# Adjacency built in superslots of two chunks instead of four

### What does this kernel compute?

```python
edge_index = jnp.stack([src, dst])
h = jnp.maximum(_layernorm(x, axis=-1), 0.0)
x = x + _L0_gnn_ref(h, edge_index, edge_attr_64, ...)   # transformer conv, 3 layers
h = jnp.maximum(_layernorm(x, axis=-1), 0.0)
x = x + _L1_gnn_ref(h, src, dst)                        # 10 steps of propagation
h = jnp.maximum(_layernorm(x, axis=-1), 0.0)
x = x + _L2_gnn_ref(h, edge_attr_32, ...)
h = jnp.maximum(_layernorm(x, axis=-1), 0.0)
x = x + _L3_gnn_ref(h, src, dst, ...)                   # attention over dst

# the step of _L1 that reads the adjacency
for _ in range(K):
    msg = h[edge_src] * norm[edge_src]
    agg = jax.ops.segment_sum(msg, edge_dst, num_segments=n)
    h = (1.0 - ALPHA) * (agg * norm) + ALPHA * feat_0
```

### What does the change do?

A superslot holds 2 chunks in place of 4 (`G4`), still for one window of 16 destinations; there are 595 superslots (5 sets of 119). The low part of chunk 0 is written by GpSimd; that of chunk 1 by VectorE in odd superslots and by ScalarE in even ones. The low parts have 4 buffers in place of 3, and the registers are loaded for 17 superslots at a time in place of 22. Tables of the setup phase are laid out for 5 sets of superslots in place of 4, with 10 indirect gathers in place of 8. The diff, cut to its core:

```diff
--- before.py
+++ after.py
-G4 = 4
+G4 = 2
 NG4 = NC // G4
 WIN = 16
 NW4 = NP // WIN
-T4 = NG4 + NW4
-Q4 = T4 // 4
+NQ = 5
+Q4 = -(-(NG4 + NW4) // NQ)
+T4 = NQ * Q4
+IW = 640
...
-                    for w in range(4):
+                    for w in range(NQ):
                         pool.indirect_dma_start(
                             out=to[0:Q4, w], out_offset=None, in_=fr.rearrange("(g e) -> g e", e=G4 * P),
                             in_offset=bass.IndirectOffsetOnAxis(ap=GI4[0:Q4, w:w + 1], axis=0)).then_inc(rec4, 16)
...
@@ -996,65 +1009,74 @@
 
         LOF = A(0, T4, G4)
         OHK = [A(6410 + 200 * k, NB, WIN, dt=bf16) for k in range(8)]
-        OHL = [al[:, 256 * k:256 * (k + 1)].bitcast(bf16).rearrange("p (a b) -> p a b", b=P) for k in range(3)]
+        OHL = [al[:, 128 * k:128 * (k + 1)].bitcast(bf16).rearrange("p (a b) -> p a b", b=P) for k in range(4)]
         WPS = [ps[:, 512 * k:512 * k + NB * WIN].rearrange("p (a b) -> p a b", b=WIN) for k in range(4)]
-        with phase(nc, "lof key lo sq lo2 used mm fl") as (block, s):
+        ROW4 = 17
+        with phase(nc, "lof key lo sq lo2 lo3 used mm fl") as (block, s):
             @block.gpsimd
             def _(pool):
+                pool.wait_ge(s["lof"], 1)
                 for t in range(T4):
-                    if t >= 3:
-                        pool.wait_ge(s["mm"], t - 2)
-                    if t == 0:
-                        pool.wait_ge(s["lof"], 1)
-                    for j in range(2):
-                        ins = pool.tensor_scalar(OHL[t % 3][:, j], iota1[:, 0:P], LOF[:, t, j:j + 1], None, ALU.is_equal)
-                    ins.then_inc(s["lo"], 1)
+                    if t >= 4:
+                        pool.wait_ge(s["mm"], t - 3)
+                    pool.tensor_scalar(OHL[t % 4][:, 0], iota1[:, 0:P], LOF[:, t, 0:1], None, ALU.is_equal).then_inc(s["lo"], 1)
 
             @block.vector
             def _(dve):
                 dve.tensor_copy(LOF, LO4).then_inc(s["lof"], 1)
-                for k in range(T4 * G4):
-                    if k >= 8:
-                        dve.wait_ge(s["used"], k - 7)
-                    dve.tensor_scalar(OHK[k % 8].rearrange("p a b -> p (a b)"), iota1[:, 0:NB * WIN], KEY4[:, k // G4, k % G4:k % G4 + 1],
-                                      None, ALU.is_equal).then_inc(s["key"], 1)
+                dve.wait_ge(s["lof"], 1)
+                for t in range(T4):
+                    if t >= 4:
+                        dve.wait_ge(s["used"], G4 * (t - 3))
+                    for j in range(G4):
+                        ins = dve.tensor_scalar(OHK[(G4 * t + j) % 8].rearrange("p a b -> p (a b)"), iota1[:, 0:NB * WIN],
+                                                KEY4[:, t, j:j + 1], None, ALU.is_equal)
+                    ins.then_inc(s["key"], 1)
+                    if t % 2:
+                        if t >= 4:
+                            dve.wait_ge(s["mm"], t - 3)
+                        dve.tensor_scalar(OHL[t % 4][:, 1], iota1[:, 0:P], LOF[:, t, 1:2], None, ALU.is_equal).then_inc(s["lo3"], 1)
 
             @block.tensor
             def _(pe):
                 for t in range(T4):
-                    if t % 22 == 0:
-                        ws = row_values(nc, ET.PE, w4row, t, 22, NP - WIN)
-                    pe.wait_ge(s["lo"], t + 1)
-                    pe.wait_ge(s["lo2"], t + 1)
+                    if t % ROW4 == 0:
+                        ws = row_values(nc, ET.PE, w4row, t, ROW4, NP - WIN)
                     if t >= 4:
                         pe.wait_ge(s["fl"], t - 3)
-                    for j in range(G4):
-                        pe.wait_ge(s["key"], G4 * t + j + 1)
-                        pe.matmul(WPS[t % 4], OHL[t % 3][:, j], OHK[(G4 * t + j) % 8], start=j == 0, stop=False).then_inc(s["used"], 1)
+                    pe.wait_ge(s["key"], t + 1)
+                    pe.wait_ge(s["lo"], t + 1)
+                    pe.matmul(WPS[t % 4], OHL[t % 4][:, 0], OHK[(G4 * t) % 8], start=True, stop=False).then_inc(s["used"], 1)
+                    if t % 2:
+                        pe.wait_ge(s["lo3"], t // 2 + 1)
+                    else:
+                        pe.wait_ge(s["lo2"], t // 2 + 1)
+                    pe.matmul(WPS[t % 4], OHL[t % 4][:, 1], OHK[(G4 * t + 1) % 8], start=False, stop=False).then_inc(s["used"], 1)
                     if t:
                         pe.wait_ge(s["fl"], t)
-                    pe.matmul(WPS[t % 4], identb[:, :], adj3[:, :, bass.ds(ws[t % 22], WIN)], start=False, stop=True).then_inc(s["mm"], 1)
+                    pe.matmul(WPS[t % 4], identb[:, :], adj3[:, :, bass.ds(ws[t % ROW4], WIN)], start=False, stop=True).then_inc(s["mm"], 1)
 
             @block.scalar
             def _(act):
                 def low_part(t):
 
-                    for j in (2, 3):
-                        ins = act.activation(OHL[t % 3][:, j], iota1[:, 0:P], ACT.Square, bias=LOF[:, t, j:j + 1], scale=-1.0)
-                    ins.then_inc(s["sq"], 1)
-                    act.wait_ge(s["sq"], t + 1)
-                    act.activation(OHL[t % 3][:, 2:4], OHL[t % 3][:, 2:4], ACT.Relu, bias=1.0, scale=-1.0).then_inc(s["lo2"], 1)
+                    o = OHL[t % 4][:, 1]
+                    if t >= 4:
+                        act.wait_ge(s["mm"], t - 3)
+                    act.activation(o, iota1[:, 0:P], ACT.Square, bias=LOF[:, t, 1:2], scale=-1.0).then_inc(s["sq"], 1)
+                    act.wait_ge(s["sq"], t // 2 + 1)
+                    act.activation(o, o, ACT.Relu, bias=1.0, scale=-1.0).then_inc(s["lo2"], 1)
 
                 act.wait_ge(s["lof"], 1)
                 low_part(0)
-                low_part(1)
+                low_part(2)
                 for t in range(T4):
-                    if t % 22 == 0:
-                        ws = row_values(nc, ET.Activation, w4row, t, 22, NP - WIN)
+                    if t % ROW4 == 0:
+                        ws = row_values(nc, ET.Activation, w4row, t, ROW4, NP - WIN)
                     act.wait_ge(s["mm"], t + 1)
-                    act.activation(adj3[:, :, bass.ds(ws[t % 22], WIN)], WPS[t % 4], ACT.Copy).then_inc(s["fl"], 1)
-                    if t + 2 < T4:
-                        low_part(t + 2)
+                    act.activation(adj3[:, :, bass.ds(ws[t % ROW4], WIN)], WPS[t % 4], ACT.Copy).then_inc(s["fl"], 1)
+                    if t % 2 == 0 and t + 4 < T4:
+                        low_part(t + 4)
 
         assert NB % 5 == 0 and STEPS % 2 == 0
         C0 = A(0, NB, D)
```

More of the change, by code:

```diff
@@ L39 @@
 BIG = 1e30
-assert NBAT == T and NB % 5 == 0 and T4 == 4 * Q4 and WIN_T0[8] == 8 * WMAX
+assert NBAT == T and NB % 5 == 0 and WIN_T0[8] == 8 * WMAX
 f32, i32, u16, bf16 = mybir.dt.float32, mybir.dt.int32, mybir.dt.uint16, mybir.dt.bfloat16
@@ L158, in build @@
         LO4 = V(high.take(T4 * G4 // 2), T4, G4, dt=u16)
-        iota1 = V(high.take(G4 * P // 2), G4 * P, dt=u16)
+        iota1 = V(high.take(IW // 2), IW, dt=u16)
         w4row = V(high.take(T4), T4, dt=i32, parts=1)
@@ L191, in cols, with cols4, keys_at @@
             return o if w < 5 else 512 + o - WIN_T0[5]
+        def cols4(w):
+            return 1024 + w * Q4 if w < 4 else 3584 + 512 - Q4
+        def keys_at(q, w):
+            return 512 * ((NQ * q + w) // 2) + G4 * Q4 * ((NQ * q + w) % 2)
         def norm_dve(dve, st, s, X, Y, call=1, tmp=A(5200, NB, D), stat=A(3225 + 1920, 2, NB)):
@@ L216, in build @@
             FS4 = V(tmp.take(NG4), NG4)
-            CIO = V(tmp.take(NG), NG)
+            CIO = V(tmp.take(max(NG, NG4)), max(NG, NG4))
             JK = V(tmp.take(NG), NG)
@@ L221, in build @@
             SLI = V(tmp.take(NC), NC, dt=i32)
[L222 to L225, removed]
+            TC, TC4 = V(tmp.take(NWIN), NWIN), V(tmp.take(NQ), NQ)
+            CNT, CNT4 = V(tmp.take(NWIN), NWIN), V(tmp.take(NQ), NQ)
+            GI, GI4 = V(tmp.take(NWIN), NWIN, dt=i32), V(tmp.take(NQ), NQ, dt=i32)
+            LO, LOW4 = V(tmp.take(NWIN), NWIN), V(tmp.take(NQ), NQ)
             TB = V(tmp.take(NWIN), NWIN)
@@ L232, in build @@
             DB = V(tmp.take(NWIN * P // 2), NWIN, P, dt=bf16)
[L233 to L237, removed]
+            D4 = V(tmp.take(NQ * G4 * P), NQ, G4 * P, dt=i32)
+            S4 = V(tmp.take(NQ * G4 * P), NQ, G4 * P, dt=i32)
+            H4 = V(tmp.take(NQ * G4 * P), NQ, G4 * P, dt=i32)
+            r4, k4 = tmp.take(max(NQ * G4 * P, NB * D)), tmp.take(max(NQ * G4 * P, NB * D))
+            R4, K4 = V(r4, NQ, G4 * P), V(k4, NQ, G4 * P)
             X0, XT = V(r4, NB, D), V(k4, NB, D)
@@ L240, in build @@
             WH = V(tmp.take(ROWS), ROWS, parts=1)
-            TR = V(tmp.take(G4 * P), G4 * P, parts=1)
+            TR = V(tmp.take(IW), IW, parts=1)
             CI, BI = V(tmp.take(T), T, dt=i32, parts=1), V(tmp.take(T), T, dt=i32, parts=1)
@@ L279, in iota @@
                                      allow_small_or_imprecise_dtypes=True)
-                iota(CIO, [[1, NG]], 0, 0).then_inc(s["cio"], 1)
```

(30 more changed lines are left out.)

### What did one profiled run look like?

How to read it: one execution, slowest core, us unless ns; L and a number is a source line. 1 busy time by engine, 2 the same in 40 slices (tenths; PEclk the granted TensorE clock), 3 DMA queues, 4 the chain that set the end, 5 groups by cost and what they waited for, 6 DMA issues and landing times. The chain is left out here.

```text
span 6524.9 us, 92150 instructions
## 1 busy us (share of the span) xinstructions
PE 4085.9 (63%) x24422; PEld 3528.7 (54%) x24422; DVE 3262.1 (50%) x10010; ACT 2840.8 (44%) x9731; POOL 3017.0 (46%) x3366
## 2 busy tenths in 40 slices
PE   2366655553466655553487777775666699976656
PEld 1355555543355555443377677774222299974655
DVE  5255544444255544443255555556666633343776
ACT  0354444431454444431444444432888800001776
POOL 5356666643366666644366666541887800000000
PEclk9966666675566666675566666665999999985555
DMA  2233333321233333321233333320000000000000
GB/s 61 52 73 78 77 77 78 74 61 37 51 77 77 77 78 78 75 54 40 52 77 75 77 74 77 72 56 13 1 1 1 1 2 2 2 17 6 1 2 17
DMA packets 504562, 309.70 MB, mean 47 GB/s; under 512 B 430833, under 2 KB 431523, under 8 KB 504073
## 3 DMA queue, kind: packets, MB, share of 16 engines
q1 hardware_dynamic: 387065, 135.58, 8.5%
q0 software_dynamic: 81152, 86.78, 7.8%
q10 hardware_dynamic: 35856, 81.61, 4.2%
HBM read 296.88 MB, written 6.82 MB: 47 GB/s over the span
## 5 line engine op out<-in xcount | busy, mean ns | idle before, releaser
L567 POOL DMA_INDIRECT arena<-node_table,arena x2490 | 2389.3, 960 | 1705.5 <-issue 648.9
L686 PE MATMUL ps<-arena 128*128 x4980 | 1274.9, 402 | 475.8 <-issue 269.9
L697 PE MATMUL ps<-arena 128*128 128x129 f32 x4980 | 1193.7, 384 | 514.8 <-DVE arena L815 252.7
L630 ACT ACTIVATE arena<-arena 128x129 f32<-128x129 f32 x2490 | 747.2, 301 | 1703.3 <-DVE arena L795 940.6
L697 PEld LDWEIGHTS ps<-arena 128*128 128x128 f32 x4980 | 1009.3, 283 | 622.6 <-DVE arena L815 297.4
L686 PEld LDWEIGHTS ps<-arena 128*128 128x128 f32 x4980 | 1029.0, 287 | 539.4 <-issue 526.7
L815 DVE TENSOR_SCALAR arena<-arena 128x128 f32<-128x128 uint16 x2490 | 889.7, 361 | 689.3 <-DMA arena<-in_attr 199.5
L795 DVE TENSOR_TENSOR arena<-ps,arena 128x258 f32<-128x258 f32 x1245 | 524.8, 422 | 887.3 <-DMA arena<-in_attr 359.5
L1080 PE MATMUL ps<-arena 128*128 128x192 bf16 x6875 | 590.4, 248 | 56.6 <-PEq L81 40.4
L1080 PEld LDWEIGHTS ps<-arena 128*128 128x128 bf16 x6875 | 588.0, 98 | 58.8 <-issue 55.3
L617 ACT ACTIVATE arena<-arena 128x256 f32<-128x256 bf16 x1245 | 615.5, 494 | 0.0
(11 more groups left out here) (298 smaller groups left out, 3691.0 us busy)
## 6 DMA issues: line engine op xcount, KB each, us to landing
arena<-in_attr SPq DMA_DIRECT2D x1245, 96.0 KB
arena<-slot_rows ACTq DMA_DIRECT2D x249, 320.0 KB
arena<-node_table,arena POOLq DMA_INDIRECT x2490
residual<-arena SPq DMA_DIRECT2D x3, 800.0 KB
arena<-residual SPq DMA_DIRECT2D x3, 800.0 KB
node_table<-arena SPq DMA_DIRECT2D x10, 165.0 KB
arena<-in_x SPq DMA_DIRECT2D x2, 800.0 KB
node_table<-arena SPq DMA_DIRECT2D x1, 825.0 KB
```

What stands on the lines that cost most here:

```text
L567: pool.indirect_dma_start(out=RING[:, t % R_SLOTS, XO:RW], out_offset=None, in_=xt_t[:, :], in_offset=bass.IndirectOffsetOnAxis(ap=IDX[:, ...
L630: ins = act.activation(PR[j % 3][:, q], PR[j % 3][:, q], ACT.Copy, accum_out=AL[w % 2][:, c:c + 1])
L686: ins = pe.matmul(UPS[j % 2][:, q * AB:(q + 1) * AB], OHT[j % 3][:, q * P:(q + 1) * P], U[:, bass.ds(b, 1), :].rearrange("p a b -> p (a b) ...
L697: ins = pe.matmul(BPS[j % 2][:, 0:AB], WOH[j % 2][:, q], RING[:, r + q, D32:D32 + AB], start=q == 0, stop=q == BT - 1)
```

### How long did it take before?

| | before |
|---|---|
| median of 3 runs | 6534.83 us (6532.68 to 6535.63) |
| the profiled execution: time, span | 6526.7 us, 6524.9 us |
| busy: TensorE, VectorE, ScalarE, GpSimd | 4085.9, 3262.1, 2840.8, 3017.0 us |
| adjacency: GpSimd's comparisons, busy | 543.9 us (792) |
| adjacency: ScalarE's copies, busy, idle before | 193.3 us (396), 99.0 us |
| adjacency: VectorE's comparisons, busy | 441.8 us (1584) |
| mean granted TensorE clock over the span | 0.705 |

### What was predicted before the run?

The prediction took the add-copy loop as the adjacency stage's bound: 643 us plus 147 of stops, 790, or 120 more than before; with TensorE's low clock on about a third, it predicted 6690 us, range 6630 to 6785.

### Did it help?

Change in run time: +1.6%.

| | before | after |
|---|---|---|
| median of 8 runs | 6530.34 us (6517.61 to 6543.51) | 6636.36 us (6625.86 to 6647.91) |
| ratio after to before, 95% interval | | 1.0162 (1.0148 to 1.0175) |
| span of the profiled execution | 6524.9 us | 6630.1 us |
| first gather of the convolutions starts at | 106.1 us | 97.8 us |
| adjacency stage | 666.5 us | 778.0 us |

The change costs 106 us (6636.36 - 6530.34). In the two traces the propagation starts 105.5 us later, and what follows it takes as long as before. The adjacency stage is 111.5 us longer; what lies before it came out some 7 us shorter, which is less than the 26 us over which the runs of one kernel spread.

What follows compares the result with a forecast made beforehand.

Steps and rivals of the forecast that it cites:

- the loop: Adjacency stage: each superslot's add waits for the previous copy; 1.08 us a turn, 595 turns, 643 us, now the bound.
- the estimate of 0.26: Adjacency loop: 0.26 us a turn for two semaphores and the weight load, beside add 0.33 and copy 0.49.
- The stops: Adjacency stage: standstills while window addresses load into registers; 35 of about 4.2 us for 17 values, 147 us.
- The 6.0 us of the 22-value stop: Kernel before, adjacency stage: each register load of 22 window addresses costs 6.0 us beyond the 1.42 us pace, 18 times.
- the lower clock of TensorE on a third of the stretch: Adjacency stage: TensorE less busy, low clock for about a third; loop there near 1.33 us, stage near 900 us.
- the sum: Adjacency stage: 643 us of loop and 147 us of stops make 790 us, 120 us more than before.
- The two more gathers in the setup: Setup phase: two additional gathers cost a few us.
- The way in which it could have been faster: Adjacency stage: chain overlaps more, GpSimd's comparison sets pace; 415 plus 147, 562 us, kernel near 6430; faster 0.09.
- the rival: Adjacency stage, set against the loop theory in follow-up runs: stops for 595 addresses instead of 396 are most of the loss.

### Why was the prediction right?

The main cause of the measured outcome is the loop through the add and the copy. Each superslot adds the window as it stands, and waits for the superslot before to have stored it; one turn takes 1.093 us, and the changed kernel makes 595 turns, 650 us, where the kernel before made 396 superslots at 1.42 us, 562 us, at the pace of ScalarE and GpSimd. With that one wait taken away, the windows taken in another order so that it can go, and all the work and register loads left, the adjacency stage fell from 778 to 550 us and the kernel from 1.6% above the kernel before to 1.8% below it. The measured 6636.36 us lies near the lower end of the range, 6630 to 6785.

- That the loop would become the bound was right, and its size too: forecast 1.08 us a turn and 643 us in all, measured 1.093 and 650. In the kernel before the loop lay hidden under 1.42 us of engine work: there, with the windows' addresses fixed and no registers loaded, taking the wait away changed nothing (6443.81 against 6438.77 us). The forecast put it together from single pieces: the add's 0.33 us, the copy's 0.49 and 0.26 for two semaphores and the weight load, an estimate with no row behind it. The trace after has 0.46 us from add to copy, 0.50 for the copy and 0.13 to the next add, so the hand-overs take 0.25.
- That the estimate of 0.26 came out was luck: 0.16 of the 0.25 us is the arithmetic on the window's address, done in the queues of TensorE and ScalarE, which the prediction did not name. With the addresses fixed when the program is built, and so no arithmetic, the hand-overs take 0.09 us. On average the arithmetic lengthens a turn by 0.11 us: in a run that reused its addresses after the first 17 superslots, two superslots took 2.19 us up to the 17th and 1.96 after it. That is some 67 us of the stage (650 against 595 x 0.98 = 583). So of the 112 us by which the stage grew, the loop without the arithmetic makes 21 us of pace (583 against 562), the arithmetic in it 67, and the additional stops 24. With fixed addresses in both kernels the changed one was only 6 us slower than the kernel before (6444.74 against 6438.77 us): to take away the wait, or to take away the loads and the arithmetic, removes all or nearly all of the loss.
- The stops were forecast at 147 us, 4.2 each, and measured at 128, 3.66 each. The 6.0 us of the 22-value stop, scaled to 17 values, would have given 4.6 and not 4.2, some 162 us in all, which is farther off. That 595 addresses must be loaded in place of 396 was right: TensorE stands still 3.88 us for 17 of them where it stood 4.92 for 22.
- The term that was wrong is the lower clock of TensorE on a third of the stretch, some 35 us by which the point of 6690 lay above the 6655 of the sum (120 us more than before). Its own working does not hold either: 595 turns of 1.33 us and 147 us of stops make 938 us of stage, not near 900. In the steady stretch between two stops the granted clock is 1.00 (2.4 GHz), though TensorE waits 0.41 us before each add there. It is 0.50 (1.2 GHz) in stretches of some 7 us around a stop: at the stop of 4818 it fell at 4820, while TensorE ran nothing for 3.88 us, and was back at 4827, behind the matmuls from 4822.41 on. The mean of 0.87 over the stage puts about a quarter of it at the lower level, so the share was not far off; but this time is the stops themselves and the first turns behind them (1.27 us a turn, from the add at 4824.32 to that at 4825.59), and both were in the price of a stop already, so the term counted them twice. Without it the sum is 19 us above the 6636.36 measured. The Trainium skill, in "TensorE: Matmul & The Clock Gate", Part 1 on the clock gate, says that TensorE falls to the lower of two clocks when it was idle and gets the full one back by sustained work; the trace agrees at the stop of 4818, with 0.50 from 4820 on.
- The two more gathers in the setup were to cost a few us. No such cost is seen: the first gather of the convolutions starts at 97.8 us in place of 106.1. Why it starts earlier is open.
- The way in which it could have been faster was that the one comparison of GpSimd would set the pace, 562 us of stage. As soon as the wait is gone the stage comes close to that, at 550 us. Not GpSimd alone sets the pace then: with fixed addresses and no wait VectorE, ScalarE and GpSimd were each busy for 97 us or more of 100. So the saving of engine work was real, 140 us of pace (562 against 595 x 0.71 = 422), and the loop took it back and 88 us more.

### What carries over to other kernels?

Before a unit of work is cut in two, look for what each unit does in series with the one before: such a chain costs its full latency per unit, and it can be invisible in the profile as long as the engines are slower (here 1.09 us under 1.42). If the loop is then the bound, less engine work buys nothing; what helps is to break it or shorten it, by making neighbours touch different data, or by moving address arithmetic out of it. When an experiment gives the number of the rival, look in its trace for what else the edit took away before the theory is dropped.

### What did the runs show of the hardware that was not expected?

- Working out an address from a register value cost about 0.11 us per turn of a loop through two engines, though each such operation, one on either engine, shows as 37 ns; the same instructions with a kept address ran at 0.98 us a turn in place of 1.093. Where the engines were not waiting for each other it cost nothing (0.71 us a superslot with and without it).
- In the changed kernel GpSimd's comparison of 128x128 took 0.60 us where it began with VectorE idle (at 4808.78) and 0.75 where it began while VectorE was in a comparison (at 4809.88), in alternate superslots; VectorE's two one-hot comparisons took 0.66 us in the first case and 0.58 in the second:

```profile
4808.78 0.60 POOL L1022 TENSOR_SCALAR al<-arena 128x128 bf16<-128x128 uint16 x1 [0.34 <-PE ps L1057]
...
4809.06 0.66 DVE L1032 TENSOR_SCALAR arena<-arena 128x400 bf16<-128x400 uint16 x2 [0.51 <-PE ps L1054]
...
4809.82 0.25 DVE L1038 TENSOR_SCALAR al<-arena 128x128 bf16<-128x128 uint16 x1
...
4809.88 0.75 POOL L1022 TENSOR_SCALAR al<-arena 128x128 bf16<-128x128 uint16 x1 [0.49 <-PE ps L1057]
...
4810.16 0.58 DVE L1032 TENSOR_SCALAR arena<-arena 128x400 bf16<-128x400 uint16 x2
```

  The Trainium skill says in "SBUF — State Buffer", on who interferes with whom, that GpSimd and a VectorE operation in a mode that uses two ports share a pair of ports as an exclusive lock, so that the one that starts second waits until the first has finished. For GpSimd the trace agrees in the direction: a wait for the end of the comparison that began at 4809.82 would have added 0.19 us, and 0.15 was seen. For VectorE it shows no such wait: its two comparisons begin 0.28 us into GpSimd's in both cases, and a wait for GpSimd's end would have added 0.32 us to the first case and 0.47 to the second. No run here took VectorE's work away, so the cause is open.
